# Second layer of a token mixer: bias additions and weight transposes placed in the first layer's attention output, gate logits and decay at other places in the order

## What was changed

Four things are altered. The two additions of a bias to all tiles (`out_b` to `xn1`, `lnb` to `xt`) leave the second layer and are done by GpSimd tile by tile in turns 7 to 22 of the attention output. The second layer's weights are transposed in its turns 20 and 21. In the second layer the gate logits stand behind two gate products instead of four, and the exponential of the decay's raw value stands behind that of the logits. The decay (`dt`, `lna`, `kex`, reciprocal) stands between the two halves of the input's turn.

```diff
@@ -1101,6 +1101,8 @@
         std, rs, shift = sb("std", [P, 2, 3], c=c), sb("rs", [P, 2, 3], c=c), sb("oshift", [P, 2, 2], c=c)
         act_norms = sem("act_norms", c)
         at, at_in = g["att"], g["at_in"]
+        m1 = g["m1"]
+        TURN_W = NT + 4
         tile = lambda n: (n % B) * TPB + n // B
         stats, var_done, std_done = (sem(n, c) for n in ("st_done", "var_d", "std_d"))
         rs_done, norm_done, tr_mm, cp_done, mm_done = (sem(n, c) for n in ("rs_d", "norm_d", "tr_d", "cp_d", "mm_d"))
@@ -1111,11 +1113,17 @@
             @block.sync
             def _(sp):
                 g["load_quarter"](sp, TPB - 1)
-                g["m1"].load(sp, a)
+                m1.load(sp, a)
 
             @block.gpsimd
             def _(pool):
-                g["m1"].clear(nc)
+                m1.clear(nc)
+                pool.wait_ge(m1.w_in, 16 * m1.loads)
+                for n in range(7, TURNS):
+                    i = tile(n - 7)
+                    pool.wait_ge(cp_done, n)
+                    nc.gpsimd.tensor_tensor(xn1[:, i, :], xn1[:, i, :], m1.out_b[:], ALU.add)
+                    nc.gpsimd.tensor_tensor(xt[:, i, :], xt[:, i, :], m1.lnb[:], ALU.add)
 
             @block.vector
             def _(dve):
@@ -1173,6 +1181,11 @@
                             ins = nc.scalar.activation(tT[:, p, 0, :], bank[p][:, 0:HD], ACT.Copy)
                         if on(n, 4):
                             ins = nc.scalar.activation(tT[:, p, 1, :], bank[p][:, HD:2 * HD], ACT.Copy)
+                        if n == TURN_W:
+                            nc.scalar.activation(m1.wT[:, 0:2, :], bank[2][:, :].rearrange("p (n f) -> p n f", n=2), ACT.Copy)
+                        if n == TURN_W + 1:
+                            nc.scalar.activation(m1.wT[:, 2, :], bank[3][:, 0:HD], ACT.Copy)
+                            nc.scalar.activation(m1.w_outT[:].rearrange("p k d -> p (k d)"), bank[3][:, HD:2 * HD], ACT.Copy)
                         if on(n, 7):
                             i = tile(n - 7)
                             ins = nc.scalar.activation(xn1T[:, i * P:(i + 1) * P], bank[6 + p][:, 0:P], ACT.Copy)
@@ -1204,6 +1217,12 @@
                     if on(n, 4):
                         for k in range(2):
                             ins = nc.tensor.transpose(bank[p][:, HD + k * P:HD + (k + 1) * P], y2[:, 1 - p, k * P:(k + 1) * P], con("ident"))
+                    if n in (TURN_W, TURN_W + 1):
+                        pe.wait_ge(m1.w_in, 16 * m1.loads)
+                        for k in range(4):
+                            w = 2 * (n - TURN_W) + k // 2
+                            src = m1.raw[:, w, k % 2, :] if w < 3 else m1.raw_o[:, (k % 2) * P:(k % 2 + 1) * P]
+                            nc.tensor.transpose(bank[2 + n - TURN_W][:, k * P:(k + 1) * P], src, con("ident"))
                     if on(n, 7):
                         ins = nc.tensor.transpose(bank[6 + p][:, 0:P], xn1[:, tile(n - 7), :], con("ident"))
                     ins.then_inc(tr_mm, 1)
@@ -1345,7 +1364,7 @@
         gate_mm, mx_done, ex_done, gates_done, gt_mm, gT_done, moe_order = S(
             "gate_mm", "mx_done", "ex_done", "gates_done", "gt_mm", "gT_done", "moe_order")
         up_mm, pick_mm, he_done, gated, down_mm, y_done = S("e_up", "e_pick", "he_done", "gated", "e_down", "y_done")
-        w_mm, w_done, pads, u_mm, g_mm, dt_mm = S("mix_tr", "mix_cp", "pads", "u_mm", "g_mm", "dt_mm")
+        pads, u_mm, g_mm, dt_mm = S("pads", "u_mm", "g_mm", "dt_mm")
         u_done, gate_done, conv_done, diff_done, blend_in, uT_done = S(
             "u_done", "gate_done", "conv_done", "diff_done", "blend_in", "uT_done")
         abs_done, relu_done, exp_done, ln_done = S("abs_done", "relu_done", "exp_done", "ln_done")
@@ -1468,20 +1487,15 @@
                     if k:
                         mm.then_inc(o_mm, 1)
 
-                pe.wait_ge(m1.w_in, 16 * m1.loads)
-                for n in range(4):
-                    for k in range(2):
-                        src = m1.raw[:, n, k, :] if n < 3 else m1.raw_o[:, half(k)]
-                        mm = nc.tensor.transpose(bank[n][:, half(k)], src, con("ident"))
-                    mm.then_inc(w_mm, 1)
-                pe.wait_ge(w_done, 4)
                 u_product(0)
                 u_product(1)
-                for n in range(4):
-                    gate_product(n)
+                gate_product(0)
+                gate_product(1)
                 for i in range(NT):
                     mm = nc.tensor.matmul(bank[7][:, i * NE:(i + 1) * NE], xn1T[:, i * P:(i + 1) * P], m1.gate_w[:], start=True, stop=True)
                 mm.then_inc(gate_mm, 1)
+                gate_product(2)
+                gate_product(3)
                 u_product(2)
                 for n in range(4, NU):
                     gate_product(n)
@@ -1575,12 +1589,6 @@
                     nc.scalar.activation(ybuf[:, :, group(n)].rearrange("p n j -> p j n"),
                                          bank[4 + n % 2][:, :].rearrange("p (j n) -> p j n", j=GJ), ACT.Copy).then_inc(y_cp, 1)
 
-                act.wait_ge(a_stage, 1)
-                nc.scalar.activation(asp[:], asp[:], ACT.Exp, scale=-1.0).then_inc(a_stage, 1)
-                for n in range(4):
-                    act.wait_ge(w_mm, n + 1)
-                    dst = wT[:, n, :] if n < 3 else w_outT[:].rearrange("p k d -> p (k d)")
-                    nc.scalar.activation(dst, bank[n][:, 0:HD], ACT.Copy).then_inc(w_done, 1)
                 act.wait_ge(pads, 1)
                 u_tile(0)
                 u_tile(1)
@@ -1588,9 +1596,12 @@
                     act.wait_ge(g_mm, n + 1)
                     nc.scalar.activation(gate[:, n, :], bank[2 + n % 2][:, :], ACT.Sigmoid, bias=m1.bg[:, n % 2:n % 2 + 1]).then_inc(gate_done, 1)
                     if n == 3:
+                        u_tile(2)
+                    if n == 1:
                         act.wait_ge(mx_done, 1)
                         nc.scalar.activation(ex, lg, ACT.Exp).then_inc(ex_done, 1)
-                        u_tile(2)
+                        act.wait_ge(a_stage, 1)
+                        nc.scalar.activation(asp[:], asp[:], ACT.Exp, scale=-1.0).then_inc(a_stage, 1)
                 u_tile(3)
 
                 for n in range(NU):
@@ -1731,7 +1742,6 @@
                 sc = Chain(dve, v_order)
                 w = sc.link
                 nc.vector.memset(ub, 0.0).then_inc(pads, 1)
-                dve.wait_ge(m1.w_in, 16 * m1.loads)
                 w(nc.vector.tensor_scalar(asp[:], a_raw[:], -1.0, None, ALU.mult))
                 nc.vector.tensor_tensor(asp[:], asp[:], a_raw[:], ALU.max).then_inc(a_stage, 1)
                 w(nc.vector.tensor_scalar(bsp[:], a_raw[:], 0.0, None, ALU.max))
@@ -1750,11 +1760,12 @@
                         apply_gate(2 * n - 11)
                 blend(NU - 1)
                 dve.wait_ge(uT_done, NU)
-                for i in range(2):
+                def turn_inputs(i):
                     half_n = slice(i * NBC // 2, (i + 1) * NBC // 2)
                     nc.vector.transpose(v[:, :, half_n].rearrange("p j n -> p n j"),
                                         uT[:, :, i * TOK // 2:(i + 1) * TOK // 2].rearrange("p k (n r) -> p n k r", r=TC)).then_inc(v_done, 1)
 
+                turn_inputs(0)
                 w(nc.vector.tensor_reduce(dt[:], dtr[:], AX, ALU.add))
                 dve.wait_ge(ln_done, 2)
                 dve.wait_ge(a_stage, 3)
@@ -1771,6 +1782,7 @@
                                             con("ramp0")[:, :, None].broadcast_to([P, TC, NS]), ALU.mult).then_inc(kex_stage, 1)
                 w(nc.vector.tensor_scalar(asp[:], asp[:], 1e-6, None, ALU.add))
                 w(nc.vector.reciprocal(asp[:], asp[:]))
+                turn_inputs(1)
                 apply_gate(4)
                 add_experts(0)
 
@@ -1834,8 +1846,6 @@
                     if m < 4:
                         ts = slice(4 * m, 4 * m + 4)
                         dve.wait_ge(o_mm, m + 1)
-                        if m == 0:
-                            dve.wait_ge(pool_stage, 3)
                         w(nc.vector.tensor_tensor(z[:, ts, :].rearrange("p i d -> p (i d)"), out_banks[m][:, :],
                                                   xn1[:, ts, :].rearrange("p i d -> p (i d)"), ALU.add))
                         for i in range(4 * m, 4 * m + 4):
@@ -1855,10 +1865,7 @@
 
             @block.gpsimd
             def _(pool):
-                nc.gpsimd.memset(gt, 0.0).then_inc(pool_stage, 1)
-                pool.wait_ge(m1.w_in, 16 * m1.loads)
-
-                nc.gpsimd.tensor_tensor(xt[:], xt[:], m1.lnb[:, None, :].broadcast_to([P, NT, D]), ALU.add).then_inc(pool_stage, 1)
+                nc.gpsimd.memset(gt, 0.0).then_inc(pool_stage, 3)
                 for n in range(NU):
                     p = n % 2
                     pool.wait_ge(conv_done, 3 * n + 3)
@@ -1868,7 +1875,6 @@
                     pool.wait_ge(diff_done, n + 1)
```

(1 more changed line is left out.)

## What the kernel has to compute

```python
# B, L, D = 4, 512, 128; hidden 256, state 16, 8 experts, top 2
xn = _layernorm(x)                      # first layer: not touched by the change
x = x + _L0_attn_ref(xn, ...) + _L0_ffn_ref(xn, ...)
xn = _layernorm(x)
x = x + _L1_attn_ref(xn, ...) + _L1_ffn_ref(xn, ...)

def _L1_attn_ref(x, W_x, b_x, W_g, b_g, conv_w, conv_b, A_raw, B_ssm, C_ssm, W_dt, b_dt, W_out, b_out, ln_g, ln_b):
    u = einsum('bld,hd->blh', x, W_x) + b_x
    g = sigmoid(einsum('bld,hd->blh', x, W_g) + b_g)
    h = conv1d(u, conv_w, width 3, one filter a channel) + conv_b
    u = u * g + h * (1.0 - g)
    dt = clip(softplus(einsum('bld,hd->blh', x, W_dt) + b_dt).mean((0, 1)), 0.001, 2.0)
    A = -softplus(A_raw)
    A_d = exp(A * dt[:, None])                        # the decay
    B_d = (A_d - 1.0) / (A + 1e-06) * B_ssm
    # scan over L: new = A_d * carry + B_d * u_t;  y_t = sum_s(new * C_ssm)
    out = einsum('blh,dh->bld', y, W_out) + b_out
    return _layernorm(x + out, ln_g, ln_b)

def _L1_ffn_ref(x, gate_w, w1, b1, w2, b2):
    gates = softmax(xt @ gate_w); top 2 of 8; tok_w = their sum
    y_e = gelu(xt @ w1[e] + b1[e], exact) @ w2[e] + b2[e]
    return sum over the chosen e of y_e * tok_w
```

## The kernel as it stood

| what | before |
| --- | --- |
| median time | 486.31 us |
| time of the profiled execution | 487.49 us |
| its span in the profile | 485.7 us |
| mean granted clock of TensorE | 0.911 of full speed |
| attention output, about 280 to 332.7 us: GpSimd busy | 0.00 us |
| VectorE busy in 300 to 320 us | 14.23 us |
| 332.7 to 340.5 us: TensorE busy, granted clock | 1.98 us, 0.50 |
| GpSimd addition of 128x128 (line 958, mean of 32) | 432 ns |
| blend on VectorE of 128x512 (line 1728, at 380.46 us) | 0.68 us |

### One profiled run, no edit

How to read it: one execution, slowest core, us unless ns; L and a number is a source line. 1 busy time by engine, 2 the same in 40 slices (tenths; PEclk the granted TensorE clock), 3 DMA queues, 4 the chain that set the end, 5 groups by cost and what they waited for, 6 DMA issues and landing times. The chain is left out here.

```text
span 485.7 us, 10292 instructions
## 1 busy us (share of the span) xinstructions
PE 390.9 (80%) x3168; PEld 266.0 (55%) x3168; DVE 307.6 (63%) x1066; ACT 291.9 (60%) x707; POOL 196.3 (40%) x279
## 2 busy tenths in 40 slices
PE   0799999986999999999970999973898456785990
PEld 0443444335777777777750577762543142665890
DVE  4664726333777777777761357777489896365096
ACT  1266858583666677666651446663578925696634
POOL 1001736403588888888863600005415760000003
PEclk9999999998899999999995579995899876997996
DMA  8120223243122222222123510000000001000003
GB/s 232 22 49 28 67 68 98 69 120 119 42 57 62 65 60 64 65 65 65 49 84 90 118 21 1 2 0 1 0 1 1 1 0 23 1 1 1 0 1 86
DMA packets 35355, 23.06 MB, mean 47 GB/s; under 512 B 10478, under 2 KB 35068, under 8 KB 35324
## 3 DMA queue, kind: packets, MB, share of 16 engines
q1 hardware_dynamic: 34908, 22.55, 17.3%
q10 hardware_dynamic: 416, 0.13, 0.1%
HBM read 13.20 MB, written 9.47 MB: 47 GB/s over the span
## 5 line engine op out<-in xcount | busy, mean ns | idle before, releaser
L449 PE MATMUL bank<-w,hT 128*128 128x385 f32 x128 | 45.6, 496 | 0.6 <-ACT stage L577 0.6
L906 ACT ACTIVATE win<-bank 128x384 f32<-128x384 f32 (+1 forms) x124 | 43.1, 399 | 0.0
L835 PE MATMUL bank<-win,wst 128*32 128x128 f32 x1024 | 42.7, 282 | 0.0
L449 PEld LDWEIGHTS bank<-w,hT 128*128 128x128 f32 x128 | 23.2, 189 | 25.0 <-issue 12.7
L1167 ACT ACTIVATE std_<-mv_,cst 128x2 f32<-128x2 f32 (+1 forms) x46 | 13.5, 296 | 37.2 <-DVE mv_ L1147 20.3
L1380 POOL TENSOR_TENSOR win<-win,lng 128x512 f32<-128x512 f32 x2 | 2.5, 1265 | 77.1 <-ACT win L1661 77.1
L835 PEld LDWEIGHTS bank<-win,wst 128*32 128x32 f32 x1024 | 25.3, 110 | 8.0 <-issue 0.6
L1396 PE MATMUL bank<-xn1T,w1e 128*128 128x512 f32 x32 | 17.7, 676 | 12.4 <-ACT he L1557 12.1
L973 POOL TENSOR_SCALAR xh<-raw,bmv,brs 128x128 f32<-128x128 f32 x32 | 25.4, 793 | 3.0 <-DVE brs L1025 2.9
L830 PE MATMUL bank<-win,cst 128*128 128x128 f32 x128 | 25.6, 283 | 0.7 <-DVE grad L1072 0.7
L966 POOL TENSOR_TENSOR xkm<-win,wst 128x256 f32<-128x256 f32 x32 | 19.6, 613 | 15.0 <-PE bank L852 12.7
(11 more groups left out here) (300 smaller groups left out, 1193.6 us busy)
## 6 DMA issues: line engine op xcount, KB each, us to landing
rows_scratch<-stage SPq DMA_DIRECT2D x32, 192.5 KB
win<-rows_scratch SPq DMA_DIRECT2D x32, 192.5 KB, 2.4
attn_scratch<-ob SPq DMA_DIRECT2D x32, 64.0 KB, 1.6
att<-attn_scratch SPq DMA_DIRECT2D x32, 64.0 KB
xt<-in_L_attn_x SPq DMA_DIRECT2D x4, 256.0 KB, 5.9
out<-win SPq DMA_DIRECT2D x4, 256.0 KB, 2.4
cst<-in_constants SPq DMA_DIRECT2D x1, 535.5 KB, 4.3
w<-in_L_attn_wk SPq DMA_DIRECT2D x2, 128.0 KB, 4.9
```

What stands on the lines that cost most here:

```text
L449: mm = nc.tensor.matmul(rows_bank(i, h)[:, 0:RC], hT[:, k, i * P:(i + 1) * P], w4[:, k, h, :], start=(k == 0), stop=(k == 1))
L835: mm = nc.tensor.matmul(dst[32 * b:32 * b + 32, 0:F], v[:, at:at + 2 * K], w_sb[:, state, first_slot(b) + h, :], start=False, stop=(h == 1 ...
L906: nc.scalar.activation(w_sb[:, state, at:at + n, :], bank[b][:, 0:n * F].rearrange("f (h g) -> f h g", h=n), ACT.Copy).then_inc(w_done, 1)
```

## Forecast, written ahead of the run

Gains of 16.1 us, all ahead of the chain through ScalarE's window weights, should carry to the end; attention output, with almost no VectorE slack, costs 7.1. Net 9.0 gives 477.3 us, range 471.5 to 483.0.

## On the chip

Change in run time: -2.5%.

The kernel after takes 474.06 us (median of 4; 473.81 to 475.7), the kernel before, run beside it on the same chip, 486.41 us: a ratio of 0.975 (95% interval 0.9726 to 0.9774), 12.35 us less. The prediction said 477.3 us in a range of 471.5 to 483.0.

The account below looks back on a forecast made before the run.

Parts of the forecast that it names:

- The start of the second layer: Second layer's first input product: with weights turned and bias added earlier, starts near 332.8 instead of 340.46, gaining 7.7 us.
- The last blend: Second layer's last blend: took 5.00 us beside GpSimd's second whole bias addition, other blends 0.68, so 4.3 us go.
- The gate logits: Second layer: logits ready after two gate products instead of four; 1.8 us counted of VectorE's 3.17 us wait.
- The decay between the halves: Input's turn, second layer: decay formed after its first half gains 3.6 us; VectorE reaching expert gating later gives back 1.3.
- The additions in the attention output: Attention output turns: GpSimd's additions collide with VectorE's normalisation, costing 0.35 us in 13 of 16 turns, 4.5 us.
- Weights and last additions: Late attention output: eight weight transposes and copies cost 2 us in two turns, the last pair of additions 0.6.

## Looking back

### Why the prediction was right, and where it was not

The main cause of the 12.35 us gained is that at two places engines no longer stand behind a bias addition of GpSimd over all tiles, directly or by the order of instructions. At the start of the second layer the first convolution starts 2.70 us behind VectorE's clearing of the pads (its first instruction there) instead of 10.40, which is 7.7 us; with the additions gone, that also needed the weight transposes gone. The last blend takes 0.69 us instead of 5.00, which is 4.3 us. Against these 12.0 us stand costs in the attention output. With additions, transposes and ScalarE's exponential of the decay's raw value all put back, the kernel took 0.9895 of before against 0.975 for the whole change, so these moves are worth 7.1 us net. The gate logits sooner add 2.6 to 3.5 us, and the decay formed sooner brought nothing; some 2 us between these figures and the 12.35 are assigned to none, and lie within the intervals.

- **The start of the second layer, forecast 7.7 us from weights and bias moved away: right in size, with a link that the prediction did not name.** With both put back but ScalarE's exponential of the decay's raw value left behind that of the logits, the convolution started at 6.17 us behind the pads; with that exponential ahead of the weight copies as well, at 10.41 us. So in the kernel before 4.2 of the 7.7 us passed through one small instruction: the exponential waited for a VectorE addition, that one for GpSimd, and the weight copies and the first product waited behind the exponential. Either edit opens this chain, the exponential moved or GpSimd's addition moved. In the kernel after VectorE's small addition ends at 335.57 us, 0.12 us before ScalarE's first copy of the input product, so by an estimate from these rows the exponential's old place would now cost 0.1 to 0.3 us; a kernel with only that put back was not run. The other 3.5 us are VectorE held until 6.2 us by GpSimd's addition. With the additions there, moving the weights brought the convolution nothing (6.16 us with the weights moved, 6.17 without). With the additions gone, the transposes alone hold it until 5.14 us.
- **The last blend, forecast 4.3 us: right.** 5.00 to 0.69 us, and again 5.00 us with the additions alone put back. That kernel took 0.9833 of before, 4.0 us more than the whole change: 3.5 us at the start and 4.3 at the blend lost, 1.6 saved in the attention output and 2.1 behind the decay. VectorE and GpSimd do not share here, one stands: the 32-column addition took 4.43 us beside GpSimd's 4.49 us and 0.19 without it. The Trainium skill, page "SBUF — State Buffer", section "SBUF: two separate sides", describes the pair of ports that both engines use as an exclusive lock, held for a whole instruction; the trace agrees, the short addition lasting as long as the long one (4.43 against 4.49 us).
- **The gate logits, forecast 1.8 us: too small.** The two traces show 2.6 us at the statistics and 0.4 lost up to the last blend; with the logits alone put back the kernel took 3.5 us more (0.9822 against 0.975), and its trace is 3.1 us longer from the pads to the end. The wait for the turned gate rows, for which the prediction took off over a microsecond, was 0.37 us.
- **The decay between the halves, forecast 3.6 less 1.3 us: this step failed.** The decay did come 3.1 us sooner, and the way from its exponential to the sum of the first experts did grow by 1.3 us, as foreseen (10.16 against 8.90 us with the decay alone put back). But that kernel took 0.9749 of before, against 0.975, each with an interval of about 1.2 us either way, and its trace is only 0.2 us longer from pads to end. What the forecast lacked is TensorE's clock: TensorE stood 2.7 us waiting for VectorE's gated experts and had a mean granted clock of 0.66 in the 3.4 us behind that, between the levels of 1.2 and 2.4 GHz, so the sum of the first experts with its selection matmuls took 7.23 us instead of 5.64. The 1.3 and these 1.6 us took back 2.9 of the 3.2 us. All eight traces fit: the sum took 5.64 us in the five where TensorE had stood at most 1.16 us before it, and 7.23 us or more in the three where it had stood 2.7.
- **The additions in the attention output, forecast to cost 4.5 us in 13 turns: this step failed most.** VectorE's normalisation did grow, from 0.35 to 0.61 us in most turns (0.51 to 0.62 in 14 of 16), but eight steady turns took 25.3 us with the additions and 25.3 without. The prediction said VectorE had almost no slack there. The windows say which engine had least: between 300 and 320 us TensorE was busy for 18.81 of 20 us before, VectorE for 14.23.
- **Weights and last additions, forecast 2.6 us: near, as far as the runs can tell.** From GpSimd's first clearing in the attention output to VectorE's clearing of the pads the stage took 69.17 us before and 71.14 after, 2.0 us more for everything added to it. With additions alone it took 69.28, with weights alone 69.57. But one and the same stage varies: with nothing added, two more executions took 68.36 and 68.63 us; with everything added, two more took 72.13 and 72.76, with a granted clock down to 0.50 in the late turns. The means of three and three lie 3.3 us apart. In the late turns TensorE has less to do, and VectorE's held normalisation counts.

The cost was overrated, 7.1 us against 2.0 in the two traces and 3.3 as the mean of all, and the gain by about 2 us (16.1 against 14.2 in the traces); the time was 3.2 us better than forecast, inside the range. Part of that is luck: the errors partly cancelled, and the profiled execution of the kernel after had a better clock in the late turns (0.89 from 329 to 332 us) than that of the kernel before (0.50).

What stays open: why TensorE's clock is granted or not in the late turns of one and the same stage, and behind one and the same wait (below). That the clock alone makes up the 1.6 us in the sum of the first experts was read from traces with the same instructions at either clock, not made by a run that changes the clock only.

### What to carry to other kernels

An instruction's price is not its duration but what its engine's order puts behind it: look for a short instruction that waits for another engine and stands ahead of work that does not need it. Where two obstacles end at different times at one place, removing one alone can gain nothing. Before pricing added work by what it does to one engine, read from the windows which engine fills the stage; a collision on an engine with a quarter of its time free cost nothing in steady turns and something only where the full engine ran empty. Where a gain on one engine makes TensorE stand, look at the granted clock behind the stand too.

### What the runs showed of the hardware

GpSimd's memset holds some VectorE instructions too. Timeline of the kernel after, with the memset of 3.52 us that ends at 384.46:

```profile
380.94 3.52 POOL L1879 MEMSET region<- 128x4096 f32 x1 [1.92 <-ACT region L1629]
...
383.59 0.19 DVE L1772 TENSOR_TENSOR asp<-bsp,asp 128x32 f32<-128x32 f32 x1
...
383.89 0.60 DVE L1774 TENSOR_SCALAR asp<-asp 128x32 f32<-128x32 f32 x1
...
384.55 0.17 DVE L1776 TENSOR_SCALAR dt<-dt 128x2 f32<-128x2 f32 x1
```

A tensor_tensor of 32 columns passed in 0.19 us in the middle of it, a tensor_scalar of 32 columns lasted 0.60 us, until the memset ended (0.18 us for the same instruction in the kernel before, where no memset ran beside it), and one behind it took 0.17. So the same memset was harmless to the one form and not to the other.

A stand of TensorE can be followed by a lower granted clock. At the sum of the first experts eight traces of the same matmuls agree. In three of them, the kernel after and the ones with the weights or the gate logits put back, TensorE had stood 2.71 to 2.72 us, and the sum took 7.23, 8.87 and 7.23 us, with groups of eight products at 1.91 us. In the other five, the kernel before among them, it had stood 0 to 1.16 us, and the sum took 5.64 us, with such groups at 1.06 us. At the sum of the second experts the stand is 2.63 or 2.64 us in all eight traces, and there the same stand went both ways: the first groups took 1.06 us in three traces (the kernel before, and those with the additions or the decay put back alone) and 1.5 to 1.9 us in the other five. So the length of the stand alone does not settle it.
